# Windowed attention of a macaron block: 64x32 TensorE tiles in separated half bursts, one root per token tile, shared PSUM banks

### What is the reference?

```python
x = x + 0.5 * ffn(layernorm(x)); x = x + attn(layernorm(x)); x = x + 0.5 * ffn(layernorm(x))

def attn_layer(x, Wqkv, qs, ksc, Wo):            # one of six in ffn
    q, k, v = heads(x @ Wqkv)                    # 16 heads of 64
    q, k = l2norm(q) * qs, l2norm(k) * ksc       # the reciprocal root
    q, k = rotary(q), rotary(k)                  # with a scale per position
    # windows of 32 queries, each against its own 32 keys and the 32 before
    sim = einsum('bhwie,bhwje->bhwij', q, look_back(k)) * 8
    sim = where(mask, -max, sim)
    return (softmax(sim) @ look_back(v)).merge_heads @ Wo
```

### What was edited?

Scores and values use array tiles of 64 rows and 32 columns: each head of a pair is a matmul of its own, on its own half of the rows, into a PSUM bank for each half, and the doubled storage of keys and values with its zeros goes. The values' order of heads is changed on the host to suit. Seven of eight heads of each group are summed into the two scores banks after the scores have been read, the eighth of both groups into a bank from the circulating three. The masks are eight bf16 matmuls of 32 columns of weights. The reciprocal root of the norms is computed once per token tile instead of for each half. Keys are evicted from PSUM in one instruction instead of two. The first half of the values' burst ends a step and the second begins the next; the two halves of the scores have the transposes of the feed-forward part between them. TensorE and ScalarE no longer wait for a semaphore value that they have passed. The orders of all engines change, and so does the depth of the pipeline.

```diff
-PARTS = [(0, 3), (3, 6), (6, 8)]
+GROUP_HEADS = HEADS // 2
+BANKED = GROUP_HEADS - 1
+PARTS = ["banked", "last"]
...
+class Waits:
+    def __init__(self, eng):
+        self.eng, self.passed = eng, {}
+    def wait_ge(self, sem, value):
+        if value > self.passed.get(sem.name, 0):
+            self.eng.wait_ge(sem, value)
+            self.passed[sem.name] = value
...
-            def scores(i, g):
+            def scores(i, half):
...
-                nc.tensor.matmul(s_bank(g), ident16[:], pair_masks[:, pair_mask_at(plan.tile[i], s)], start=True, stop=False, skip_group_check=True)
-                for j in range(4 * g, 4 * g + 4):
+                if half == 0:
...
+                    wait(pe, lowered, 2 * plan.wholes[i])
+                    wait(pe, o_done, plan.of_part(i, 0) - len(PARTS))
                     for b in range(BLOCKS):
...
-                        last = nc.tensor.matmul(s_bank(g)[rows, at:at + P], qT[:, j, rows], keys,
-                                                start=False, stop=True, skip_group_check=True, tile_position=(0, WINDOW * b))
-                last.then_inc(s_full, 1)
+                        for g in range(2):
+                            rows, at = slice(64 * g, 64 * g + 64), 64 * g + WINDOW * (b % 2)
+                            nc.tensor.matmul(s_bank(g)[WINDOW * b:WINDOW * (b + 1), :], ident16[rows, at:at + WINDOW],
+                                             pair_masks[rows, pair_mask_at(plan.tile[i], s, b // 2)],
+                                             start=True, stop=False, skip_group_check=True, tile_position=(64 * g, WINDOW * b))
+                pe.wait_ge(qT_done, plan.of_half(i, half))
+                pe.wait_ge(kT_done, plan.of_key_half(i, half))
+                for j in range(4 * half, 4 * half + 4):
+                    for b in range(BLOCKS):
+                        for g in range(2):
...
+                            last = nc.tensor.matmul(s_bank(g)[queries, j * PAIR_KEYS:(j + 1) * PAIR_KEYS], qT[64 * g:64 * g + 64, j, queries], keys,
+                                                    start=False, stop=True, skip_group_check=True, tile_position=(64 * g, WINDOW * b))
+                if half == 1:
+                    last.then_inc(s_full, 1)
...
+                def head(group, n, bank, at):
+                    keys = slice(64 * group, 64 * group + 64)
                     for b in range(BLOCKS):
-                        last = nc.tensor.matmul(bank[rows, at:at + 2 * VALUES], pT[:, j, rows], v_win[:, i % 2, b, :, j * VALUES:(j + 1) * VALUES],
-                                                start=True, stop=True, skip_group_check=True, tile_position=(0, WINDOW * b))
-                last.then_inc(tenant_full, 1)
+                        rows = slice(WINDOW * b, WINDOW * (b + 1))
+                        last = nc.tensor.matmul(bank[rows, at:at + VALUES], pT[keys, n, rows], v_win[keys, i % 2, b, n * VALUES:(n + 1) * VALUES],
+                                                start=True, stop=True, skip_group_check=True, tile_position=(64 * group, WINDOW * b))
+                    return last
+                if half == 1:
+                    head(1, BANKED, last_bank, VALUES).then_inc(last_of_second, 1)
+                for n in range(4) if half == 0 else range(4, BANKED):
+                    head(0, n, s_bank(0), n * VALUES)
+                    last = head(1, n, s_bank(1), n * VALUES)
+                if half == 1:
+                    last.then_inc(banked_full, 1)
+                    pe.wait_ge(last_of_second, plan.wholes[i + 1])
+                    head(0, BANKED, last_bank, 0).then_inc(tenant_full, 1)
...
# order on TensorE after, in each step:
+                times_v(i - 3, 1)
+                project(i - 2, "v", 1)
+                project(i - 1, "k", 0)
+                turn_output(i - 3, 0)
+                turn_output(i - 3, 1)
+                project(i - 1, "q", 0)
+                turn_q(i - 2, 0)
+                times_wo(i - 3)
+                turn_k(i - 2, 0)
+                turn_k(i - 2, 1)
+                ffn_tokens(i - 3)
+                project(i - 1, "k", 1)
+                turn_q(i - 2, 1)
+                scores(i - 2, 0)
+                ffn_columns(i - 3)
+                scores(i - 2, 1)
+                ffn_up(i - 3, 0)
+                ffn_up(i - 3, 1)
+                ffn_up(i - 3, 2)
+                project(i - 1, "q", 1)
+                project(i - 1, "v", 0)
+                ffn_down(i - 3)
+                turn_probs(i - 2, 0)
+                turn_probs(i - 2, 1)
+                times_v(i - 2, 0)
...
# ScalarE, evac_k:
-                for h2 in range(2):
-                    r = slice(64 * h2, 64 * h2 + 64)
-                    last = nc.scalar.activation(kT[r, 4 * half:4 * half + 4, h2, at:at + P], bank[r], ACT.Copy)
-                last.then_inc(kT_done, 1)
+                nc.scalar.activation(kT[:, 4 * half:4 * half + 4, at:at + P], bank.rearrange("p (j t) -> p j t", j=4), ACT.Copy).then_inc(kT_done, 1)
...
# GpSimd:
-            def root(i, half):
+            def root(i):
...
+                    pool.wait_ge(q_norm2, plan.of_half(i, 1))
+                pool.wait_ge(k_norm2, plan.of_key_half(i, 1))
+                RsqrtOfTwoInputs(pool, newton, STEPS * i, norm2[:, at], rnorm[:, at], na[:, at], nb[:, at], norm2c[:, at]).steps()
```

More of the change, by code:

```diff
@@ L87, in mask_at, with pair_mask_at, heads_of_group @@
     return slice(at * QUAD, (at + 1) * QUAD)
-def pair_mask_at(tile, slot):
-    at = EDGE_TILES.index(tile) + 1 if tile in EDGE_TILES else 0
-    return slice((2 * at + slot) * 512, (2 * at + slot + 1) * 512)
+def pair_mask_at(tile, slot, blocks):
+    at = 2 * (2 * (EDGE_TILES.index(tile) + 1 if tile in EDGE_TILES else 0) + slot) + blocks
+    return slice(at * 512, (at + 1) * 512)
+def heads_of_group(group):
+    return [4 * (n % 4) + 2 * group + n // 4 for n in range(GROUP_HEADS)]
 def wait(eng, sem, value):
@@ L186, in steps, with layernorm_to_columns @@
             self.step()
-def layernorm_to_columns(nc, base, xT, ident, psum, name, first, scratch=None, sync=None, gpsimd=None, shifted=False, keep=None, scalar=None):
+def layernorm_to_columns(nc, base, xT, ident, psum, name, first, scratch=None, sync=None, gpsimd=None, shifted=False, keep=None):
     with ExitStack() as ctx:
@@ L199, in layernorm_to_columns @@
         rstd, ta, tb = sb("rstd", [P, TILES]), sb("ta", [P, TILES]), sb("tb", [P, TILES])
-        summed, mean_done, reduced, var_done = (sem(x) for x in ("summed", "mean_done", "reduced", "var_done"))
+        averaged, reduced = sem("averaged"), sem("reduced")
         newton, normed, turned, evacuated = (sem(x) for x in ("newton", "normed", "turned", "evacuated"))
@@ L312, in tenants_of_step @@
         order = [
[L313 to L330, removed]
+            ("V", i - 3),
+            ("OT0", i - 3),
+            ("OT1", i - 3),
+            ("QT0", i - 2),
+            ("WO", i - 3),
+            ("KT0", i - 2),
+            ("KT1", i - 2),
+            ("XT", i - 3),
+            ("QT1", i - 2),
+            ("XN", i - 3),
+            ("H0", i - 3),
+            ("H1", i - 3),
+            ("H2", i - 3),
+            ("FO", i - 3),
+            ("PT0", i - 2),
+            ("PT1", i - 2),
         ]
@@ L506, in stack @@
         layernorm_to_columns(nc, base, xT, ident, psum, name + "_in", TILES - plan.counts[0],
-                             (tokens(straight), tokens(squares)), load_first_projection, clear, shifted=True,
-                             keep=None if load_constants else keep, scalar=clear_more)
+                             (tokens(crossed), tokens(squares)), load_first_projection, clear, shifted=True,
+                             keep=None if load_constants else keep)
         block = ctx.enter_context(nc.Block())
@@ L520, in move_v @@
                     wait(sp, o_done, len(PARTS) * plan.wholes[i - 1])
-                now, before, into = v_tok[:, s, half, :], v_tok[:, 1 - s, half, :], v_win[64 * half:64 * half + 64, s, :, half, :]
+                now, before, into = v_tok[:, s, half, :], v_tok[:, 1 - s, half, :], v_win[64 * half:64 * half + 64, s, :, :]
                 own = 0 if s == 0 else WINDOW
@@ L541, in _ @@
         @block.tensor
-        def _(pe):
+        def _(tensor):
+            pe = Waits(tensor)
             def project(i, what, half):
@@ new lines, in scores @@
+                pe.wait_ge(qT_done, plan.of_half(i, half))
[3 more added lines that the diff above has]
+                        for g in range(2):
+                            of_head = kT[64 * g:64 * g + 64, j, :]
+                            if s == 0 and b == 0:
+                                keys = of_head.rearrange("p (c r) -> p c r", r=WINDOW)[:, 0:2 * BLOCKS:2 * BLOCKS - 1, :]
+                            else:
+                                at = s * P + (b - 1) * WINDOW
+                                keys = of_head[:, at:at + PAIR_KEYS]
```

(122 more changed lines are left out.)

114 lines of the change are left out of this document (45 added, 69 removed).

### What did one profiled run look like?

One profiled execution on the slowest core, in us unless ns is written; L12 is line 12 of the kernel. 1 busy time (PEld: TensorE's weight loads), 2 busy tenths in 40 slices (PEclk: granted clock), 3 DMA queues, 4 the chain that ended last, 5 costly groups with the idle time before them and its releaser, 6 DMA issues. The chain is left out here.

```text
span 1016.9 us, 29599 instructions; the slowest of 8 cores (1012.2 to 1016.9 us)
## 1 busy us (share of the span) xinstructions
PE 934.3 (92%) x10554; PEld 662.0 (65%) x10554; DVE 766.7 (75%) x1665; ACT 671.8 (66%) x1197; POOL 777.9 (76%) x1715
## 2 busy tenths in 40 slices
PE   3799999999999999799998587699999999999985
PEld 1367676776767766467776466267777777676764
DVE  4578878878888887677887465578887878888873
ACT  5466767767677676667867342376767867777673
POOL 4888888888888888788887040688888888888870
PEclk9899999999999999999999788799999999999998
DMA  7621252414324243142222000721344434343220
GB/s 194 185 64 46 63 131 65 107 45 130 107 64 118 59 106 111 44 106 53 65 55 65 1 1 5 245 68 52 85 112 101 130 93 132 106 116 101 65 64 10
DMA packets 59912, 88.28 MB, mean 87 GB/s; under 512 B 10876, under 2 KB 30584, under 8 KB 58232
## 3 DMA queue, kind: packets, MB, share of 16 engines
q1 hardware_dynamic: 59768, 86.39, 32.0%
HBM read 36.10 MB, written 0.20 MB: 36 GB/s over the span
## 5 line engine op out<-in xcount | busy, mean ns | idle before, releaser
L559 PE MATMUL psum<-f_w_qkv,xT 128*128 128x512 f32 x580 | 303.5, 621 | 7.3 <-PEq L192 3.4
L1064 POOL TENSOR_TENSOR f_qk<-f_straight,f_rnorm 128x512 f32<-128x512 f32 x192 | 196.4, 1044 | 0.2
L868 DVE TENSOR_TENSOR f_straight<-psum,f_turn_tables 128x512 f32<-128x512 f32 x192 | 131.3, 684 | 85.0 <-ACT f_squares L769 84.9
L794 ACT ACTIVATE kT<-psum 64x512 f32<-64x512 f32 x196 | 116.2, 593 | 81.3 <-PE psum L627 80.2
L814 ACT ACTIVATE f_oT<-psum 128x512 f32<-128x512 f32 x94 | 56.3, 600 | 145.5 <-PE psum L662 145.5
L870 DVE TENSOR_TENSOR f_crossed<-psum,f_turn_tables 128x512 f32<-128x512 f32 x192 | 130.7, 681 | 0.0
L1052 POOL TENSOR_TENSOR f_straight<-f_straight,f_crossed 128x512 f32<-128x512 f32 x98 | 124.7, 1272 | 5.3 <-DVE f_crossed L870 5.3
L559 PEld LDWEIGHTS psum<-f_w_qkv,xT 128*128 128x128 f32 x580 | 94.0, 195 | 52.3 <-issue 35.4
L1046 POOL TENSOR_TENSOR f_straight<-f_straight,f_crossed 128x512 f32<-128x512 f32 x94 | 119.8, 1274 | 0.0
L651 PE MATMUL psum<-v_win,f_pT 128*32 128x130 f32 x3008 | 103.1, 275 | 4.4 <-DVE xT L1002 3.1
L674 PEld LDWEIGHTS psum<-f_oT,f_w_o 128*128 128x128 f32 x752 | 90.8, 191 | 23.9 <-issue 21.8
(11 more groups left out here) (138 smaller groups left out, 1851.3 us busy)
## 6 DMA issues: line engine op xcount, KB each, us to landing
v_win<-v_tok SPq DMA_DIRECT2D x282, 130.0 KB, 2.4
f_w_qkv<-in_Wqkv SPq DMA_DIRECT2D x12, 1024.0 KB, 8.0
v_win<-v_tok SPq DMA_DIRECT2D x188, 65.0 KB, 2.0
f_w_qkv<-in_Wqkv SPq DMA_DIRECT2D x12, 512.0 KB, 9.4
f_w_o<-in_Wo SPq DMA_DIRECT2D x12, 512.0 KB, 5.8
f_w<-in_W SPq DMA_DIRECT2D x12, 341.0 KB
f_qk_scales<-in_qk_scales SPq DMA_DIRECT2D x12, 128.0 KB, 3.7
f_w<-in_W SPq DMA_DIRECT2D x12, 128.0 KB
```

The costliest lines, as they stand in the source:

```text
L559: nc.tensor.matmul(psum[:, "qkv".index(what), :], xT[:, column(t):column(t) + P], w_qkv[:, l % 2, at:at + 512], start=True, stop=True).the ...
L794: last = nc.scalar.activation(kT[r, 4 * half:4 * half + 4, h2, at:at + P], bank[r], ACT.Copy)
L868: dve.tensor_tensor(by_head(straight[:, c, :]), by_head(bank), cos.unsqueeze(1).broadcast_to([P, 8, DHEAD]), ALU.mult)
L1064: return pool.tensor_tensor(by_head(qk[:, c, :]), by_head(straight[:, c, :]), spread(rnorm[:, at:at + 8], [P, 8, DHEAD]), ALU.mult)
```

### What were the times without the change?

| what | value |
|---|---|
| time, median of 2 runs | 1019.14 us (1018.55 to 1019.73) |
| the profiled execution's own time | 1018.72 us |
| its span, slowest core | 1016.9 us |
| PE busy | 934.3 us (92%), 10554 passes |
| PE weight loads | 662.0 us (65%) |
| DVE busy | 766.7 us (75%) |
| ACT busy | 671.8 us (66%) |
| POOL busy | 777.9 us (76%) |
| scores, 3008 passes of 128 columns | 101.9 us busy |
| values, 3008 passes of 130 columns | 103.1 us busy |
| projections, 580 passes of 512 columns | 303.5 us busy |

### What was expected?

The prediction took TensorE to bound the feed-forward-plus-attention stacks. From 1019 us it took 99 for shorter bursts and masks and added 28 for waits, giving 948; it predicted 950 us, range 905 to 1030.

### Did it help?

The edit cost 2.8% of the run time.

The change makes the kernel slower: 1048.65 us median (1042.13 to 1058.29, 11 runs) against 1019.89 us (10 runs), a ratio of 1.0278 with a 95% interval of 1.0244 to 1.0311. The forecast was 950 us, range 905 to 1030. In some executions two or more cores are granted a lower clock than the rest, whatever the kernel; where an experiment's profile is of such an execution, the cores at about 0.97 are read.

A forecast was written before the change was run, and what follows sets the result against it.

The forecast's parts named there:

- TensorE bounds the stacks: Feed-forward-plus-attention stacks: TensorE busy 99.93 of 100 us, so time taken from it comes off the end until something else takes over.
- the bursts and masks: Two attention bursts per tile: passes save 1.5 to 2.0 us, masks some 0.3; about 2.1 us a tile, 99 us over 47.
- starting them does not seem to be what sets the round: Start of a burst: three loads and three matmuls in 20 ns, so streaming sets the round; 65 to 80 ns per eight.
- The prediction's own warning: Long attention bursts: if issue or instruction supply holds passes about 20 ns apart, 256 take 5.1 us, about 1070 us; slower 0.21.
- the waits that come back: Per tile: busier DVE, four norms before one root and both score halves ending together give back 0.6 us, 28 us in all.
- VectorE's share of busy time: In the stacks: DVE, at 83%, rises above 90% at the shorter period; one reason for the 0.6 us a tile given back.

The follow-up runs named there:

- half-pass kernel: Changed kernel with half the attention passes, 192 or 195 columns each, leaving out every second head's scores and values: 1002.17 us, ratio 0.9847 to the kernel before.

### Why was the prediction wrong?

The prediction gave 950 us: the attention bursts and masks take 2.1 us less per tile, 99 us over 47 tiles, and 28 us come back as waits. The kernel took 1048.65 us, slower than the 1019.89 us before. The main cause of the slowdown is the supply of TensorE's instructions. The change doubles the attention passes from 6016 to 12032, the bursts use up instructions faster than they arrive, and TensorE stands still: 31.7 us of idle time that no engine ends on the slowest core, 3.5 us before. The instructions come in packets of 16 KB, 256 at a time, and on the eight cores 159 of 161 such stops end 1.2 to 1.6 us after a packet has landed. With half as many attention passes, of a length that keeps the bursts about as long, and all else as changed, the stops are gone and the kernel took 1002 us: 46 us less, 8 of them by a shorter values burst.

**Right: TensorE bounds the stacks.** It was busy 99.93 of 100 us in a stretch of the second stack, and the kernel without its stops was shorter by some 38 us.

**Mis-sized: the bursts and masks.** The prediction had 8 to 10 ns a pass from rounds of eight array tiles and 2.1 us saved per tile. Measured between the stops, a pass takes 12.2 to 13.0 ns: values 1.66 us (2.12 before), each half of the scores 0.78 us (1.01 before), masks 0.22 us (0.62 before for two). That is 0.92 + 0.40 = 1.3 us per tile, 62 us over 47 tiles.

**Failed: "starting them does not seem to be what sets the round".** This step judged supply from the first 20 ns of a burst, three loads and three matmuls, and so put it at nothing in the sum. Such a window shows how fast instructions start that are already there, not how many are there. From the start of a packet of 256 instructions to TensorE's next pass the trace has 2.2 to 2.9 us, and a burst runs through the packet's 126 passes in 1.6 us. The prediction's own warning, that instruction supply might hold passes to 20 ns each, had the right cause in the wrong form: the pace is 12 to 13 ns and the stops are whole, 0.2 to 5 us, at a few places in the stream. Its price of about 1070 us was also added up short: 47 us for longer bursts, 28 for the waits, less 14 for the masks, on 1019, is 1080. Cutting the old kernel's attention matmuls in two, with no change of order, array tiles or streamed columns, is enough for the stops: on four cores with the clock of before the median span was 1038.5 against 1014.1 us, 2.4% longer, and two cores compared stopped at the same pass.

**Missed: the stops cost clock as well.** Behind a stop of 4.57 us TensorE ran at half its clock, and the 12 passes behind it took 2.93 us, elsewhere 1.60:

```profile
795.79 0.61 PE L605 MATMUL psum<-kT,f_qT 64*32 64x64 f32 x33
800.98 0.43 PE L605 MATMUL psum<-kT,f_qT 64*32 64x64 f32 x4 [4.57 <-issue]
801.33 2.93 PE L746 MATMUL psum<-f_xnT,f_w 128*128 128x128 f32 x12
```

The stretches of the changed kernel before, in and behind two long stops (PE, PEld, DVE, ACT, POOL busy; granted clock, DMA share, GB/s):

```profile
780.00:796.00 16.00, 15.61 (x312) 11.01 (x313) 12.44 (x26) 10.76 (x20) 10.49 (x21) 1.00 0.40 101
796.00:801.00 5.00, 0.43 (x35) 0.26 (x28) 0.85 (x2) 1.43 (x2) 2.99 (x3) 0.93 0.70 236
801.00:805.00 4.00, 4.00 (x18) 3.31 (x19) 2.39 (x6) 1.42 (x4) 0.00 (x0) 0.50 0.02 4
805.00:810.00 5.00, 4.75 (x89) 3.11 (x91) 3.78 (x8) 3.97 (x7) 1.61 (x7) 0.78 0.00 0
858.00:863.00 5.00, 0.37 (x24) 0.32 (x24) 0.67 (x2) 1.27 (x1) 2.80 (x3) 0.88 0.59 238
863.00:870.00 7.00, 7.00 (x48) 5.04 (x30) 4.53 (x9) 4.01 (x7) 0.17 (x1) 0.60 0.01 2
```

A clock of 0.50 from 801 to 805 us is the lower of the two levels, 1.2 GHz. At half clock 4 us do the work of 2, at 0.78 5 us that of 3.9, and at 0.60 7 us that of 4.2: by this estimate the two stops cost about 6 us more than their 9.2 us.

**Mis-sized: the waits that come back.** The prediction gave 0.6 us a tile, for VectorE and for scores that end together. Measured it is about 1.0 us. From the start of the last feed-forward product to the start of the values TensorE now takes 2.43 us (720.24 to 722.67 us in the timeline of the changed kernel), where the median before for the same products and transposes was 1.64 us: 0.8 us more. Between 715.8 and 722.1 us ScalarE has two table loads of 1.28 us, three gelus, two exponentials and a square to do, and the second transposes wait for the exponentials. Another 0.2 us is put down to the wait for the normalised outputs: the four passes of projections in front of the outputs' transposes take 2.01 us until these start, where the same four took 0.96 and 0.86 us before. Of 1.3 us only 0.3 is left: in the trace the lower quartile of a step is 17.72 us after and 18.04 us before, 15 us over 47 steps. The prediction put this term first on VectorE's share of busy time, which was to rise above 90%. It did not: in a stretch of the first stack (100 to 200 us) it was 84% before and after.

So the sum reads: 62 us saved in bursts and masks, 47 given back by the softmax and output chains, and some 43 lost to the stops and the clock: 1020 - 62 + 47 + 43 = 1048. For the last term there are two figures. The half-pass kernel showed 38 us. On the slowest core the stops are 28 us longer than before (31.7 against 3.5), and the mean clock of 0.958 in place of 0.972, over the two spans, is an estimated 15 us more, 43 together. The sum is no closer than that, as the kernel's own runs spread over 16 us.

**What stays open.** Why some packets come late and others do not was not tried. Stops of up to 2.5 us have their packet already under way when they begin, in all but one of 133 cases. Of the 26 longer ones, 25 have a packet that starts only 0.2 to 2.9 us after TensorE has stopped. On the slowest core the four stops of over 2.5 us (from 738, 773, 796 and 858 us) all fell into stretches in which the layer's weights were being moved by DMA, at a DMA share of 0.39 to 0.70, while stops of about 1 us (209, 482, 556 us) fell into stretches with none. That this traffic delays the packets is likely by this, and not isolated. Nor was it shown that the chain on ScalarE can be shortened in this order: a square moved out of it cut TensorE's wait for the exponentials from 20.7 to 6.1 us in the half-pass kernel and cost 57 us, since VectorE's norms and with them a residual and its PSUM bank came later; with the norms moved too, 16 us of that came back on cores with the same clock.

### What carries over to other kernels?

Before splitting matmuls to fill more array tiles, count instructions over the burst as well as columns: if the count doubles, look in a trace for bursts that stop at the same pass on all cores, with nothing to end the wait. Prefer fewer, wider passes; here the same columns in half the passes took the kernel from 1048 to 995 us in an execution with no core below a clock of 0.96 (it left out products, so it bounds the gain and does not deliver it). And take what a burst saves through the engine that works between two bursts before booking it: if that chain is as long as TensorE's other work meanwhile, the saving becomes a wait.

### What did the runs show of the hardware?

- TensorE's instructions come in packets of 16 KB on a queue of their own, 256 to a packet: 87 for 22315 instructions (10554 loads, 10554 passes, 1207 others), 133 for 34111. When TensorE ran dry, it went on 1.2 to 1.6 us after the next packet had landed. In the Trainium skill, "Runtime: NRT & Kernel Launch", section "Instruction fetch mechanics", says that each engine's store is a FIFO refilled in 16 KiB blocks of 256 instructions over the sequencer's own DMA queue; the trace agrees, with 2.18 MB in 133 packets. The same section says that this fetch is "mostly hidden". It was in the kernel before (3.5 us of idle time by issue, none of it behind a landed packet) and was not in the kernel after (31.7 us).
- A pass with its weight load, on eight array tiles of 64x32 with 64 columns, takes 12.2 to 13.0 ns over 64 or 128 passes, less than half of the 32 to 33 ns of a pass with 128 columns on four. "TensorEngine Tiling (Array Packing)" in the Trainium skill, section "Performance Considerations", gives each matmul about 60 cycles of overhead, 25 ns at 2.4 GHz as an estimate from that page; the bursts here are below it, so it did not bound the pace of passes on independent array tiles.
- Eight bf16 masks of 512 columns on eight array tiles took 0.22 us together, start to start; one on the whole array took 0.31 us.
